# Global attention and windowed attention with FFN on one core: four operations moved to other places in their engines' order

### What is the reference?

```python
# global attention, H = 8 query heads, KV = 2 key heads, D = 32
scores = einsum(q, k) / sqrt(D);  attn = softmax(scores)
out = einsum(attn, v) * silu(gate)
x = layernorm(x + out @ Wo)

for l in range(2):                      # windows of 64 tokens, 8 heads of 64
    h = shift_token(x)
    q, k, v = split(h @ wqkv[l])
    q, k = xpos(l2norm(q) * qs, l2norm(k) * ks)
    x = x + local_attention(q, k, v) @ wo[l]
    h = layernorm(shift_token(x)) * lg[l] + lb[l]
    a, g = split(h @ w1[l] + b1[l])
    x = x + (a * gelu(g)) @ w2[l] + b2[l]
x = layernorm(y + x)                    # y: the input of the two layers
```

### What does the change do?

In the global attention, GpSimd's scaling of the first half of the output of batch n-1 moves to the head of its batch, ahead of the two copies for batch n+1, and VectorE's silu of the second half of the gate moves ahead of normalise. In the drain of each layer, VectorE's normalise of the first FFN batch moves ahead of the residual add of its step; one step later, TensorE runs the first FFN matmul pair (`up(n, 0, 0)`) ahead of the weighted sums, and ScalarE runs the scaling ahead of its copies of turned probabilities and the first GELU behind them. The wait for the FFN's weights moves with them.

```diff
--- before.py
+++ after.py
@@ -298,12 +298,12 @@
             pool.tensor_tensor(rstd[:, 1, :], rstd[:, 0, :], mhalf[:], ALU.pow).then_inc(rstd_link.sem, 1)
 
         def batch(n, p, cur, nxt, prev):
+            if prev:
+                gated(n - 1, 0)
             if nxt:
                 duplicate_q(n + 1)
             if nxt:
                 duplicate_k(n + 1)
-            if prev:
-                gated(n - 1, 0)
             if cur:
                 keep_v(n, p, 0)
             if cur:
@@ -853,13 +853,13 @@
                 residual(n - 1, norm, BANK_OF["projected"])
                 statistics(norm)
             M(7, 2)
+            if nxt:
+                silu(n + 1, 1 - p, 1, BANK_OF["gate", 1])
             if prev:
                 normalise(n - 1, norm)
             M(7, 3)
             if prev:
                 norm.add(dve.tensor_copy(xtok[:, bass.ds((n - 1) * TT, TT), :], y[:]))
-            if nxt:
-                silu(n + 1, 1 - p, 1, BANK_OF["gate", 1])
 
         def head(n, p):
             split = Chain(dve, split_link, n, passed)
@@ -1357,6 +1357,9 @@
             if there(Q_LAG):
                 turn_q(*back(n, t, Q_LAG), there)
             yield
+            if there(P_LAG[0]) and not there(P_LAG[1]):
+                pe.wait_ge(cw_loaded.sem, cw_loaded.at(n // B - 1, CW))
+                up(n - B, 0, 0)
             if there(PV_LAG):
                 weighted(*back(n, t, PV_LAG))
             yield
@@ -1418,8 +1421,8 @@
             last.then_inc(f_turned.sem, 1)
 
         def ffn(n, b, final):
-            up(n, b, 0)
             if b > 0:
+                up(n, b, 0)
                 down(n - 1, 1)
             up(n, b, 1)
             if b > 0:
@@ -1459,7 +1462,6 @@
             pe.wait_ge(ln_link.sem, ln_link.at(n0 - 1, 3 * TT))
             pe.sem_inc(passed, 1)
             yield from over_tiles(pe, l, step, between, True)
-            pe.wait_ge(cw_loaded.sem, cw_loaded.at(l, CW))
             for b in range(B):
                 ffn(n0 + b, b, l == LAYERS - 1)
             down(n0 + B - 1, 1)
@@ -1511,9 +1513,15 @@
                 squares(*back(n, t, QK_LAG))
             if there(PV_LAG + 1):
                 keep_oT(*back(n, t, PV_LAG + 1))
+            last_probs = there(P_LAG[0]) and not there(P_LAG[1])
+            if last_probs:
+                act.wait_ge(cw_loaded.sem, cw_loaded.at(n // B - 1, CW))
+                scale_h(n - B)
             for r in range(2):
                 if there(P_LAG[r]):
                     keep_pT(*back(n, t, P_LAG[r]), r)
+            if last_probs:
+                gelus(n - B, 0)
             yield
             if there(EXP_LAG):
                 exponentials(*back(n, t, EXP_LAG), 1)
@@ -1541,7 +1549,8 @@
                                bias=frstd[:, b % 2, 2, t:t + 1]).then_inc(f_normed.sem, 1)
 
         def ffn(n, b, final):
-            gelus(n, 0)
+            if b > 0:
+                gelus(n, 0)
             gelus(n, 1)
             if b + 1 < B:
                 scale_h(n + 1)
@@ -1554,8 +1563,6 @@
         for l in range(LAYERS):
             n0 = l * B
             yield from over_tiles(act, l, step, begun=True)
-            act.wait_ge(cw_loaded.sem, cw_loaded.at(l, CW))
-            scale_h(n0)
             for b in range(B):
                 ffn(n0 + b, b, l == LAYERS - 1)
         for b in range(B - 3, B):
@@ -1639,6 +1646,8 @@
                 reciprocals(*back(n, t, DIV_LAG), there)
                 divide(*back(n, t, DIV_LAG), 1)
                 divide(*back(n, t, DIV_LAG), 0)
+            if there(DIV_LAG) and not there(MAX_LAG):
+                normalise(n - B)
             yield
             if there(MAX_LAG):
                 maxima(*back(n, t, MAX_LAG))
@@ -1727,8 +1736,6 @@
             def between(i):
                 if i == FIRST_TURN:
                     statistics(n0)
-                if i == FIRST_RESULT:
-                    normalise(n0)
                 if i == SECOND_TURN:
                     statistics(n0 + 1)
```

### Where does the old version spend its time?

How to read it: one execution, slowest core, us unless ns; L and a number is a source line. 1 busy time by engine, 2 the same in 40 slices (tenths; PEclk the granted TensorE clock), 3 DMA queues, 4 the chain that set the end, 5 groups by cost and what they waited for, 6 DMA issues and landing times.

```text
span 1108.0 us, 28648 instructions
## 1 busy us (share of the span) xinstructions
PE 1028.5 (93%) x8896; PEld 623.3 (56%) x8896; DVE 891.5 (80%) x1608; ACT 751.5 (68%) x1949; POOL 544.6 (49%) x541
## 2 busy tenths in 40 slices
PE   5899999999999888999999988996999999998995
PEld 3545554555544334777767765443677776766442
DVE  2767879778797668999999985657999999996785
ACT  3556666666666537899999984234999999996344
POOL 5102021020111157898988862107888898882231
PEclk8899999999999988999999999998999999999998
DMA  6000000000000010111111111001111111110011
GB/s 184 1 11 2 11 11 0 10 0 10 10 0 1 1 39 20 30 40 31 36 36 30 38 29 41 1 0 49 30 31 39 29 37 35 31 38 12 0 29 48
DMA packets 62066, 28.63 MB, mean 26 GB/s; under 512 B 41098, under 2 KB 52148, under 8 KB 62004
## 3 DMA queue, kind: packets, MB, share of 16 engines
q1 hardware_dynamic: 61572, 27.66, 11.6%
q10 hardware_dynamic: 432, 0.20, 0.1%
HBM read 8.82 MB, written 2.10 MB: 10 GB/s over the span
## 4 chain that ended last, share of the span: by engine, by line
PE 45%; DVE 30%; issue 16%; ACT 4%; DVEq 2%; POOL 2%; DMA 1%; SPq 0%; ACTq 0%; POOLq 0%
DVE b_probs L1624 6%; PE ps_b L1395 6%; PE ps_a L388 5%; PE ps_a L398 5%; DVE b_rc L1584 5%; PE ps_a L408 5%; PE ps_a L411 4%; PE ps_b L1404 4%; PE ps_a L376 3%; DVE b_kT L1610 3%; DVE b_rs L1582 3%; DVE b_ss L1589 2%; PE ps_b L1238 2%; PE ps_a L367 2%; PE ps_a L419 1%
## 5 line engine op out<-in xcount | busy, mean ns | idle before, releaser
L1491 ACT ACTIVATE b_probs<-ps_b,b_bias,b_rn 128x128 f32<-128x128 f32 x512 | 226.4, 464 | 27.2 <-DVE b_bias L1603 27.1
L615 ACT ACTIVATE a_probs<-ps_a 128x512 f32<-128x512 f32 x256 | 147.4, 601 | 100.9 <-PE ps_a L398 99.7
L725 DVE TENSOR_REDUCE a_nmax<-ps_a 128x1 fp32r<-128x512 f32 x256 | 167.9, 684 | 54.7 <-PE ps_a L388 52.0
L1152 POOL TENSOR_TENSOR b_rn<-b_rn,b_mhalf 128x16 f32<-128x16 f32 x64 | 187.6, 2931 | 0.7 <-POOL b_rn L1147 0.7
L1238 PE MATMUL ps_b<-b_wqkv,b_hT 128*128 128x512 f32 x256 | 126.2, 617 | 5.3 <-DVE b_rs L1582 3.2
L1158 POOL TENSOR_TENSOR b_qk<-b_rc,b_rs 128x512 f32<-128x512 f32 x64 | 81.3, 1271 | 83.6 <-DVE b_rs L1582 83.5
L398 PE MATMUL ps_a<-a_qT,a_kT 97*128 97x512 f32 x256 | 117.7, 485 | 3.5 <-ACT a_probs L615 2.7
L388 PE MATMUL ps_a<-a_kT,a_qT 96*128 96x512 f32 x256 | 105.1, 443 | 4.3 <-DVE a_nmax L725 1.9
L270 POOL COPY a_q<-a_q 128x1024 f32<-128x1024 f32 x8 | 8.4, 1055 | 203.3 <-DVE a_q L745 203.3
L1491 ACT ACTIVATION_READ_ACCUMULATOR b_probs<-ps_b,b_bias,b_rn 128x1 f32 x512 | 107.9, 211 | 0.0
L1395 PE MATMUL ps_b<-c_hg,c_w 128*128 128x512 f32 (+1 forms) x192 | 90.4, 595 | 3.1 <-issue 2.1
(11 more groups left out here) (123 smaller groups left out, 2242.5 us busy)
## 6 DMA issues: line engine op xcount, KB each, us to landing
b_vmix<-b_v SPq DMA_DIRECT2D x128, 128.0 KB, 2.3
a_qT<-a_nmax SPq DMA_DIRECT2D x256, 0.5 KB, 1.9
a_xstage<-in_x SPq DMA_DIRECT2D x8, 256.0 KB, 2.8
out_x<-xtok SPq DMA_DIRECT2D x8, 256.0 KB, 2.3
b_wqkv<-in_wqkv SPq DMA_DIRECT2D x2, 768.0 KB, 5.4
c_w<-in_w SPq DMA_DIRECT2D x2, 341.0 KB
b_xpos<-in_xpos SPq DMA_DIRECT2D x1, 512.0 KB, 7.1
b_wo<-in_lwo SPq DMA_DIRECT2D x2, 256.0 KB, 5.5
```

Source lines behind the costliest of these rows:

```text
L615: act.activation(probs[:, h // G, h % G, t, :], ps[:, ST_BANK + i % NST, :], ACT.Exp, scale=SM_SCALE).then_inc(exp_ready.sem, 1)
L725: dve.tensor_reduce(nmax[:, h, t:t + 1], ps[:, S_BANK + t % 2, :], AX_X, ALU.max, negate=True).then_inc(max_ready.sem, 1)
L1152: pool.tensor_tensor(rn[:, t, :], rn[:, t, :], mhalf[:], ALU.pow).then_inc(rn_link.sem, 1)
L1491: act.activation(probs[:, t % 2, e, :], ps[:, S_BANK + r, a * P:(a + 1) * P], ACT.Exp, scale=rn[:, t, h:h + 1], bias=bias[:, t % 2, e:e + ...
```

### What were the times without the change?

| what | value |
|---|---|
| time, median of 3 runs | 1106.53 us (1104.87 to 1107.99) |
| profiled execution: its own time, span of the trace | 1109.77 us, 1108.0 us |
| granted TensorE clock, mean | 0.979 of full speed |
| busy: TensorE, VectorE, ScalarE, GpSimd | 93%, 80%, 68%, 49% |
| TensorE waits for VectorE's split of the queries (L376 on L753) | 6.6 us, 7 times |
| ScalarE waits for GpSimd's output scaling (L621 on L282) | 6.6 us, 6 times |
| VectorE waits for GpSimd's reciprocal root ahead of normalise (L792 on L298) | 8.1 us, 7 times |
| TensorE waits for ScalarE's copy of the result (L376 on L688) | 7.0 us, 6 times |
| first FFN matmuls (L1395) | 192, 595 ns each, 90.4 us |
| GELU (L1533) | 48, 685 ns each, 32.9 us |

### What was predicted before the run?

TensorE, busy for 93% of the span, was taken as the bound, so only its waits could be won. The terms summed as 1106.5 - 4.3 - 0.2 + 1.4 = 1103.4 us, 8 times in 10 within 1099.8 to 1107.4 us.

### What happened to the run time?

The edit hardly moved the run time (-0.29%).

| what | before | changed |
|---|---|---|
| time, median of 7 runs | 1105.37 us (1103.37 to 1107.99) | 1101.58 us (1101.20 to 1102.61) |
| ratio of changed to before | | 0.9971, 95% interval 0.9960 to 0.9982 |
| span of the profiled execution | 1108.0 us | 1099.6 us |
| granted TensorE clock, mean of the profiled execution | 0.979 | 0.986 |

The account below looks back on a forecast made before the run.

Parts of the forecast that it names:

- the first part: Global attention: moving GpSimd's output scaling earlier stops it stretching VectorE's small subtraction, which TensorE waits for; six batches, -4.3 us.
- The step on VectorE's gain: Global attention: VectorE finishes its split of the keys 0.83 - 0.11 = 0.72 us sooner, less than TensorE's 0.85 us wait.
- The step on the silu: Global attention: the 0.68 us silu fills a wait of about 1.1 us, but ScalarE's copy does not move; -0.2 us.
- The step on the drain: Each layer's drain: earlier normalise saves up to 1.1 us, but FFN matmuls moved ahead delay the second batch; +1.4 us, both layers.
- The way to the other side: Value copies stretch the subtraction, the gain vanishes, the FFN's delay of 1.4 us per layer stays: 1109 us; slower, chance 0.08.
- the whole third part: Drain and first FFN batch of both layers: normalise ahead of the residual add, first FFN matmuls ahead of weighted sums; +1.4 us.

### Why was the prediction right, and which of its terms were off?

The prediction, 1103.4 us from 1106.5 us, so 3.1 us faster, agrees with the measured gain of 3.2 us (2.0 to 4.4 us). The time of 1101.58 us lies in the range of 1099.8 to 1107.4 us. Both mechanisms that it named are in the traces. That 3.1 and 3.2 us lie so close is in part luck, as the traces give a gain of 4.2 us: the gain of the first part was taken 1.0 us too small and the loss in the drain 0.3 us too large, against 0.2 us for the silu that did not come.

**The main cause.** GpSimd's output scaling, 1.27 us long, ran beside VectorE's small low-part subtraction and stretched it from 0.42 to 1.24 us. VectorE's larger subtraction came later by that, and TensorE, busy for 93% of the span, waited 0.85 us for it ahead of the turn of the keys, in each of six batches. In the changed kernel this wait is gone, and a batch takes 45.22 us instead of 46.09 us. With the scaling alone moved away, the kernel took 1101.34 us beside 1105.29 us (ratio 0.9961, 0.9946 to 0.9976), and a batch again 45.22 us. With the scaling moved but another GpSimd multiplication of 1.04 us put where it had stood, the subtraction took 1.01 us and the batch 45.85 us, and the kernel was no faster than before (1.0013, 0.9996 to 1.0031). In both cases, with the scaling and with the other multiplication there, the subtraction ended 0.28 us after GpSimd's operation did: 186.29 after 186.01 us, and 182.77 after 182.49 us. This is what the Trainium skill states in "SBUF — State Buffer", section "Who interferes with whom": "A DVE instruction with two SBUF inputs contends with a GpSimd instruction that reads SBUF", and the one that comes later is blocked until the other is done. The traces agree: the subtraction, 0.42 us long by itself, had started 0.31 us after GpSimd's operation and ended behind it.

**The step on VectorE's gain** took 0.72 us per batch, 0.83 us from the small subtraction less 0.11 us, since the large one takes 1.41 us in the first batch. The mechanism was right and the size off: the large one takes 1.22 us in the changed kernel, less than the 1.30 us of before. In the first batch both of GpSimd's value copies ran beside it; now the first copy is over by then, and GpSimd waits 1.12 us for TensorE ahead of the second. That the copies are the reason for 1.41 against 1.22 us was not tested by itself. VectorE finishes 0.90 us sooner (2.46 us from the start of the small to the end of the large subtraction before, 1.56 us now), the batch gets 0.88 us shorter, and the term is -5.3 us and not -4.3 us. TensorE's wait of 0.85 us, the most that the step held to be possible, was passed by 0.03 us.

**The step on the silu** took -0.2 us for moving it ahead of normalise, as the next batch's start hangs on ScalarE's copy. The move is worth nothing: a batch takes 45.22 us with and without it. It filled 0.6 us of VectorE's wait ahead of normalise (1.11 us before, 0.52 us now), and VectorE waits 0.61 us longer for TensorE's scores right behind.

**The step on the drain** said that the first matmul pair of the FFN, moved ahead of the last weighted sums, outweighs the earlier normalise, and that the second batch's turn and its normalise come 0.7 us later in each layer, +1.4 us in all. The direction was right; the traces show 0.55 and 0.57 us, 1.1 us in all. With only the earlier normalise, the first layer's stretch from the first to the eighth turn was 1.15 us shorter in the trace (60.76 instead of 61.91 us); with the matmuls ahead too, and the first stage as before, 0.56 us longer (62.47 us). The difference of 1.71 us is about the matmuls' own time, 1.8 us. Before, this pair had run while TensorE would else have waited for the second batch's normalise: from that batch's turn of the residual to its turn of normalised values it is 5.25 us with the pair between them and 5.23 us without it. Ahead of the turn of the residual the pair delays this whole chain.

The step also said that TensorE already waited 0.63 us for that normalise. The line it rests on is one of the weight loads, and its idle time is put down to no operation; TensorE's matmuls of that turn, at 678.33 us, had no idle time ahead of them. The wait came with the change: 0.55 us, and 0.75 us ahead of the second matmul pair. The step's sum did not use the 0.63 us.

**The way to the other side**, that the value copies stretch the subtraction as the scaling did, did not come about: the first copy ends at 180.83 us and the small subtraction starts at 180.88 us. The second copy starts at 181.95 us, beside the large subtraction (181.22 to 182.44 us), and it was the copy that became longer, 0.63 instead of 0.29 us, and ended 0.14 us after the subtraction.

**Times and traces.** By the traces, 5.3 - 1.1 = 4.2 us were won, near the upper end of the measured interval. At a mean granted clock of 0.985 the changed kernel took 1101.58 and 1101.95 us and the kernel before 1105.42 to 1106.46 us, about 4 us more. The smaller ratio goes with the clock: no execution of the changed kernel had more than 0.986, and 13 of 32 of the kernel before had 0.988. The loss in the drain is shown by the traces alone. The kernel with the scaling alone moved, which does without it, took 1101.34 us beside 1101.58 us, and with the drain part alone the kernel took 1.0024 times as long as before (1.0013 to 1.0034), but at the same mean clock, 0.984, 1106.18 to 1107.41 us beside 1106.97 to 1107.30 us. Whether the moved operations themselves make the higher clock rarer stays open.

### What carries over to other kernels?

Where two engines slow each other, look in the timeline for a small operation with the duration of a large one, and find a batch in which its neighbour is absent: that batch holds the price. Move the operation of the engine that has slack, here GpSimd with inputs ready some 10 us before use, beside operations that are not stretched. Before work is moved into another chain's drain, ask what it ran beside and what it will stand ahead of: 1.8 us of matmuls cost nothing while they ran beside the next batch's chain of turn, statistics and normalise, and about their full time in front of it.

### What did the runs show of the hardware?

The granted clock fell in some executions behind the same short idle time and in others not. In the drain of the second layer TensorE idles for 2.32 us ahead of the turned probabilities. The timeline and two windows of the kernel with the scaling alone moved, and then of the kernel before, with the same program in this stage (of a window: its bounds, its length, busy time and instructions of TensorE, its weight loads, VectorE, ScalarE, GpSimd; then the granted clock, DMA share and GB/s):

```profile
1001.88 1.09 PE L1312 MATMUL ps_b<-ident_sb,b_probs 128*128 128x128 f32 x4 [2.32 <-DVE b_probs L1624]
```

```profile
998.00:1002.00 4.00, 1.68 (x29) 1.40 (x24) 2.54 (x12) 3.73 (x16) 1.24 (x2) 0.94 0.01 2
1002.00:1006.00 4.00, 3.89 (x44) 3.52 (x44) 1.55 (x5) 0.65 (x2) 0.03 (x1) 0.64 0.00 0
```

```profile
1010.87 0.63 PE L1312 MATMUL ps_b<-ident_sb,b_probs 128*128 128x128 f32 x4 [2.32 <-DVE b_probs L1624]
```

```profile
1007.00:1011.00 4.00, 1.68 (x29) 1.41 (x24) 2.54 (x12) 3.72 (x16) 1.25 (x2) 1.00 0.01 2
1011.00:1015.00 4.00, 2.89 (x47) 2.53 (x47) 2.27 (x7) 1.17 (x2) 0.02 (x1) 1.00 0.00 0
```

After the same 1.68 us of work in 4 us, one went on at 0.64 of full speed, so mostly at the lower of the two levels (1.2 GHz), and the other at full speed (2.4 GHz). The four turns behind the idle time took 1.09 instead of 0.63 us, and the first turn of normalised values came 8.40 instead of 7.29 us behind the turn of the residual: a loss of 1.1 us, as much as the whole third part costs. The clock fell there in three of the six traces of this case; what decides it, none of them shows. The kernel before spreads by clock as well: its 13 runs with a mean granted clock of 0.988 took 1103.21 to 1104.55 us, those at 0.982 or less 1108.07 to 1112.58 us. So differences of 1 us are read from stretches of the traces with equal clock.

The Trainium skill, in "TensorE: Matmul & The Clock Gate", section "Part 1: The HAM clock gate", describes a gate that is released by activity and closes after idle time. The lengths of 1.09 and 0.63 us at the two levels, and the fall behind an idle time in the one execution, agree with it; in the other the clock stayed up behind the same idle time.
